# Rows normalised once per tile, the walk in three words, and another opening order in a gated expert kernel

### What does this kernel compute?

```python
def _layernorm(x, axis=-1, eps=1e-05):
    m = jnp.mean(x, axis=axis, keepdims=True)
    v = jnp.var(x, axis=axis, keepdims=True)
    return (x - m) / jnp.sqrt(v + eps)
...
        expert_ids = jnp.minimum(tid // tokens_per_expert, E - 1)
        out = jnp.zeros_like(hidden_states)
        for e in range(E):
            g = jax.nn.silu(jnp.einsum('bsd,fd->bsf', hidden_states, Wg[e]))
            u = jnp.einsum('bsd,fd->bsf', hidden_states, Wu[e])
            y = jnp.einsum('bsf,df->bsd', g * u, Wd[e])
            out = jnp.where((expert_ids == e)[..., None], y, out)
        return out
...
    x = x + jnp.tanh(g_xattn[0]) * _L0_xattn_ref(_layernorm(x, axis=-1), itok_BxS_13_99985, ctx_2048, ctx_2048, ctx_2048)
    x = x + jnp.tanh(g_ffn[0]) * _L0_ffn_ref(_layernorm(x, axis=-1), L0_ffn_gate_w, L0_ffn_up_w, L0_ffn_down_w, L0_ffn_gate_scale, L0_ffn_up_scale, L0_ffn_down_scale)
```

### What was edited?

X is normalised once for each of the 16 tiles, without the mask, and its two f16 parts stay in the storage of the second block's tiles (X2), whose layout changes from groups to tiles; a step reads the parts of its tile there, at an address from a register. The mask moves into the scale with which Y is added (y_step). The walk is three words with two bits for each step in place of one code a step, and all steps of VectorE, ScalarE and GpSimd are written out in place of loops. Three expert matrices are loaded at the start and the fourth after the second and third gather, into places of their own. The sort's one-hot rows are made by 16 small operations in place of 2 large ones, the sort's matmuls come ahead of half of the first expert's transposes, the order is copied ahead of the first expert's scale, and ten matmuls whose result is not used stand ahead of the first tile's transposes.

```diff
-        X2 = sb("X2", [P, GROUPS, 2, KC, TPG, P], F16)
+        X2 = sb("X2", [P, TILES, 2, KC, P], F16)
...
+        def expert_rows(e):
+
+            if e < 2:
+                return cs[:, e]
+            return X2[:, KC * e:KC * e + KC].rearrange("p t a k i -> p t (a k i)").bitcast(F32)
...
-            if isinstance(tile, int):
-                return X2[:, tile // TPG, part, :, tile % TPG, :]
-            return X2[:, ds(tile >> 2, 1), part, :, ds(tile & 3, 1), :].rearrange("p a k b i -> p (a k b) i")
+            return X2[:, tile, part]
+
+        def x_tile(tile, part, k):
+            return X2[:, ds(tile, 1), part, k, :].rearrange("p t i -> p (t i)")
 
...
-                return X2[:, g, part, k, :, :].rearrange("p t i -> p (t i)")
-            return X2[:, ds(g, 1), part, k, :, :].rearrange("p g t i -> p (g t i)")
+                return X2[:, g * TPG:(g + 1) * TPG, part, k, :]
+            return X2[:, ds(g * TPG, TPG), part, k, :]
 
         def slab_slot(n):
-            return n % 2 if first_slab(6) <= n < EARLY else n % 4
...
-        def experts(s, lo, code):
-
-            if lo % 2 == 0:
-                return code & 3, (code >> 2) & 3
-            return (s - ((code >> 4) & 15)) & 3, code & 3
+        def walk_words(engine):
+
+            engine.wait_ge(walk_done, 1)
+            return [None] * WORDS
+
+        def load_word(engine, words, i):
+
+            words[i] = engine.value_load(walk[0:1, i:i + 1], min_val=0, max_val=4 ** PER_WORD - 1)
+
+        def expert_of(words, s):
+            return (words[s // PER_WORD] >> (2 * (s % PER_WORD))) & 3
...
-            sp.dma_start(cs[:, 0], ctx_v[E - 1]).then_inc(ctx_in[0], 16)
-            sp.dma_start(cs[:, 1], ctx_v[E - 2]).then_inc(ctx_in[1], 16)
+            for e in range(E - 1):
+                sp.dma_start(expert_rows(e), ctx_v[E - 1 - e]).then_inc(ctx_in[e], 16)
             sp.dma_start(gx[:], g_xattn.partition_broadcast(P)).then_inc(params_in, 16)
             sp.dma_start(gf[:], g_ffn.partition_broadcast(P)).then_inc(params_in, 16)
             sp.dma_start(gs_rows[:], gate_scale.rearrange("(c p) -> c p", p=P)).then_inc(params_in, 16)
             sp.dma_start(us_rows[:], up_scale.rearrange("(c p) -> c p", p=P)).then_inc(params_in, 16)
-            sp.dma_start(dsc[:], down_scale.partition_broadcast(P)).then_inc(params_in, 16)
+            sp.wait_ge(gathered[1], 32)
+            sp.dma_start(expert_rows(E - 1), ctx_v[0]).then_inc(ctx_in[E - 1], 16)
 
...
-            for e in range(2, E):
-
-                sp.wait_ge(mT_done, KC * (e - 1))
-                sp.wait_ge(ssq_done, e - 1)
-                sp.dma_start(cs[:, e % 2], ctx_v[E - 1 - e]).then_inc(ctx_in[e % 2], 16)
...
-            def step_scalars(s, tile):
-
-                g.tensor_tensor(step_ln[:, ds(s, 1), :], ln_tab[:, ds(tile, 1), 0, :],
...
-            for s in range(6):
-                step(s, s)
-            with pool.Fori(3, 6) as half:
-                step(2 * half, 6)
-                step(2 * half + 1, 7)
-            for s in range(12, STEPS):
+            for s in range(STEPS):
...
-            def normalise(s, tile):
-                act.wait_ge(step_ln_done, s + 1)
-                if isinstance(s, int):
-                    mul, add = step_ln[:, s, 0:1], step_ln[:, s, 1:2]
-                else:
-                    mul, add = (step_ln[:, ds(s, 1), i:i + 1].rearrange("p a i -> p (a i)") for i in range(2))
-                a.activation(xn[:], xs_tile(tile), ACT.Identity, scale=mul, bias=add).then_inc(xn_done, 1)
-
-            def x_high(s):
-                act.wait_ge(xT_done, s + 1)
-                a.activation(xTh[:], XT[:], ACT.Copy, scale=X_SCALE).then_inc(xhi_done, 1)
+            def normalise(tile):
+                act.wait_ge(ln_done, tile + 1)
+                if tile:
+                    act.wait_ge(xT_done, tile)
+                a.activation(xn[:], xs[:, tile, :], ACT.Identity, scale=ln_tab[:, tile, 0, 0:1],
+                             bias=ln_tab[:, tile, 0, 1:2]).then_inc(xn_done, 1)
+
+            def x_high(tile):
+                act.wait_ge(xT_done, tile + 1)
+                a.activation(x2_part(tile, 0), XT[:].rearrange("p (k i) -> p k i", k=KC),
...
             squares(0)
             squares(1)
             expert_high(0, range(KC), MT_FIRST)
-            act.wait_ge(params_in, 80)
+            normalise(0)
+            act.wait_ge(params_in, 64)
             a.activation(tgx[:], gx[:], ACT.Tanh).then_inc(tanh_done, 1)
             a.activation(tgf[:], gf[:], ACT.Tanh).then_inc(tanh_done, 1)
-            normalise(0, 0)
+            x_high(0)
+            squares(2)
+            normalise(1)
             expert_high(1, range(2), MT_SECOND)
-            x_high(0)
-            expert_high(1, range(2, KC), MT_SECOND)
-            squares(2)
-            act.wait_ge(walk_done, 1)
+            words = walk_words(act)
+            load_word(act, words, 0)
 
...
-            for i in range(2):
-                c = slice(i * TILES // 2, (i + 1) * TILES // 2)
-                v.tensor_tensor(row_hot[:, c, :], iota_q[:].unsqueeze(1).to_broadcast([P, TILES // 2, P]),
-                                row_f[:, c].unsqueeze(2).to_broadcast([P, TILES // 2, P]),
-                                ALU.is_equal).then_inc(row_hot_done, 1)
+            for c in range(TILES):
+                ins = v.tensor_scalar(row_hot[:, c, :], iota_q[:], row_f[:, c:c + 1], None, ALU.is_equal)
+                if (c + 1) % (TILES // 2) == 0:
...
+            step_no(v.scalar_tensor_tensor(out=e_of[:, 0:STEPS], in0=step128[:], scalar=bound[:, 2:3], in1=past2[:],
+                                           op0=ALU.is_gt, op1=ALU.add))
+            expert_low(0, [0], MT_FIRST)
+            dve.wait_ge(sort_v, chained[0])
+            step_no(v.scalar_tensor_tensor(out=e_pairs[:], in0=e_of[:, 1::2], scalar=4.0, in1=e_of[:, 0::2],
+                                           op0=ALU.mult, op1=ALU.add))
+            dve.wait_ge(gathered[0], 16)
+            v.bn_stats(stats[:, 0, 0, :], xs[:, 0, :]).then_inc(stats_done, 1)
+            dve.wait_ge(sort_v, chained[0])
+            step_no(v.scalar_tensor_tensor(out=e_quads[:], in0=e_pairs[:, 1::2], scalar=16.0, in1=e_pairs[:, 0::2],
+                                           op0=ALU.mult, op1=ALU.add))
+            dve.wait_ge(stats_done, 1)
+            v.bn_aggr(mv[:, 0, 0, :], stats[:, 0, 0, :]).then_inc(aggregated, 1)
+            dve.wait_ge(sort_v, chained[0])
+            v.tensor_copy(e_words[:, 2:3], e_quads[:, 4:5])
+            step_no(v.scalar_tensor_tensor(out=e_words[:, 0:2], in0=e_quads[:, 1:4:2], scalar=256.0,
+                                           in1=e_quads[:, 0:3:2], op0=ALU.mult, op1=ALU.add))
+            dve.wait_ge(aggregated, 1)
+            prepare(0, 0, 1)
+            dve.wait_ge(sort_v, chained[0])
+            v.tensor_copy(walk[:], e_words[:]).then_inc(walk_done, 1)
+            expert_low(0, range(1, KC), MT_FIRST)
 
             def slab_big(n, slot):
 
...
+            def x1_low(tile):
+                x_low(x2_part(tile, 1), XT[:].rearrange("p (k i) -> p k i", k=KC), x2_part(tile, 0),
+                      xhi_done, tile + 1).then_inc(xlo_done, 1)
...
+            def step_y_scale(s, e):
+
+                dve.wait_ge(ys_done, min(s, E - 1) + 1)
+                if s == 0:
+                    dve.wait_ge(mask_done, 1)
+                v.tensor_tensor(y_step[:, s:s + 1], mask[:, s:s + 1], y_scale[:, ds(e, 1)],
+                                ALU.mult).then_inc(y_step_done, 1)
+
+            def add_expert(s):
+
+                dve.wait_ge(y_step_done, s + 1)
                 dve.wait_ge(y_done, s + 1)
-                if xn_reads is not None:
-                    dve.wait_ge(xn_done, xn_reads)
-                row = xs_tile(tile)
-                v.scalar_tensor_tensor(out=row, in0=Y[:], scalar=y_scale[:, ds(e, 1)], in1=row,
+                dve.wait_ge(xn_done, min(s + 2, TILES))
+                row = xs_tile((s - expert_of(words, s)) & (TILES - 1))
...
-            expert_turn(0, range(KC - 1), MT_FIRST)
-            expert_sum(0)
+            expert_turn(0, range(KC // 2), MT_FIRST)
             pe.wait_ge(tile_tok_done, 1)
             pe.wait_ge(rank_read, 1)
...
-            expert_turn(0, [KC - 1], MT_FIRST)
+            expert_sum(0)
+            expert_turn(0, range(KC // 2, KC), MT_FIRST)
             expert_sum(1)
             expert_turn(1, range(KC), MT_SECOND)
-            pe.wait_ge(params_in, 80)
-            pe.wait_ge(mscale_done, 2)
-            t_.matmul(SMALL[:, 160:160 + IC], gs_rows[:], ident[0:IC, 0:IC], is_transpose=True, start=True, stop=True)
-            t_.matmul(SMALL[:, 176:176 + IC], us_rows[:], ident[0:IC, 0:IC], is_transpose=True, start=True,
-                      stop=True).then_inc(scales_T, 1)
+            for i in range(10):
+                t_.matmul(XT[:], row_hot[:, 0, :], row_hot[:, 0:KC, :].rearrange("p c i -> p (c i)"),
```

(153 more changed lines are left out.)

163 lines of the change are left out of this document (38 added, 125 removed).

### What does the profiler show before the change?

One profiled execution on the slowest core, in us unless ns is written; L12 is line 12 of the kernel. 1 busy time (PEld: TensorE's weight loads), 2 busy tenths in 40 slices (PEclk: granted clock), 3 DMA queues, 4 the chain that ended last, 5 costly groups with the idle time before them and its releaser, 6 DMA issues.

```text
span 430.0 us, 6865 instructions
## 1 busy us (share of the span) xinstructions
PE 390.5 (91%) x1991; PEld 195.8 (46%) x2012; DVE 231.0 (54%) x477; ACT 188.8 (44%) x305; POOL 172.7 (40%) x209
## 2 busy tenths in 40 slices
PE   3259879999998999899999999999999999999991
PEld 3125545565554554444444444444444444444440
DVE  5665789978867778487643522323422225322234
ACT  4446457677777865666342222222222222222220
POOL 3443649854686547799650710000800001600003
PEclk9769999999999999999999999999999999999996
DMA  6582501211112031232100110000100000200002
GB/s 212 181 288 80 148 2 50 73 27 49 50 51 73 27 99 30 70 94 79 26 0 2 50 49 2 0 2 0 73 24 0 0 0 0 99 0 1 2 0 98
DMA packets 10509, 22.67 MB, mean 53 GB/s; under 512 B 1624, under 2 KB 1648, under 8 KB 10480
## 3 DMA queue, kind: packets, MB, share of 16 engines
q1 hardware_dynamic: 7920, 13.92, 10.9%
q0 software_dynamic: 2560, 8.39, 5.7%
HBM read 18.11 MB, written 4.19 MB: 52 GB/s over the span
## 4 chain that ended last, share of the span: by engine, by line
PE 75%; DVE 7%; POOL 5%; DMA 4%; issue 3%; ACT 2%; another core or an unknown queue 1%; DVEq 1%; ACTq 0%; SPq 0%; POOLq 0%
PE bank L1317 35%; PE bank L1233 18%; PE bank L1324 17%; PE bank L1164 5%; POOL w_sum L481 3%; POOL W L484 2%; DMA xs<-in_x,order 1%; DMA cs<-in_ctx 1%; PE bank L1186 1%; DVE Ml L881 1%; DMA ws<-in_L_ffn_up_w 1%; DVE stats L890 1%; DVE w_big L887 1%; DVE xs L1145 1%
## 5 line engine op out<-in xcount | busy, mean ns | idle before, releaser
L1317 PE MATMUL bank<-X,W 128*128 128x512 f16 (+1 forms) x768 | 173.5, 380 | 1.0 <-DVE late_norms L1084 1.0
L1317 PEld LDWEIGHTS bank<-X,W 128*128 128x128 bf16 x768 | 74.9, 98 | 92.0 <-DVE late_norms L1084 2.5
L1095 DVE SCALAR_TENSOR_TENSOR cs<-bank,up_mul,cs 128x512 f32<-128x512 f32 x48 | 36.0, 749 | 108.0 <-PE bank L1317 106.4
L1324 PE MATMUL bank<-W,cs 128*128 128x512 bf16 x355 | 86.3, 379 | 2.9 <-DVE X L907 1.8
L681 ACT ACTIVATE cs<-bank,gate_mul 128x512 f32<-128x512 f32 x48 | 32.9, 684 | 76.6 <-PE bank L1317 76.5
L525 POOL TENSOR_TENSOR xs<-xs,X 128x512 f32<-128x512 f32 x12 | 15.3, 1274 | 121.3 <-DVE X L1142 121.0
L688 ACT ACTIVATE cs<-cs 128x512 f16<-128x512 f32 x47 | 29.5, 628 | 76.0 <-DVE cs L1095 76.0
L1324 PEld LDWEIGHTS bank<-W,cs 128*128 128x128 f16 x376 | 36.5, 98 | 45.2 <-issue 1.8
L1103 DVE TENSOR_TENSOR cs<-cs 128x512 f16<-128x512 f32 x47 | 35.3, 751 | 36.8 <-ACT cs L688 36.8
L481 POOL TENSOR_TENSOR w_sum<-ws,w_big 128x512 f32<-128x512 f32 x36 | 47.4, 1316 | 4.9 <-DVE w_big L887 2.8
L484 POOL TENSOR_TENSOR W<-w_sum,w_big 128x512 bf16<-128x512 f32 (+1 forms) x36 | 47.5, 1319 | 3.4 <-POOL w_sum L481 1.1
(11 more groups left out here) (147 smaller groups left out, 425.1 us busy)
## 6 DMA issues: line engine op xcount, KB each, us to landing
cs<-in_ctx SPq DMA_DIRECT2D x4, 1024.0 KB, 5.6
ws<-in_L_ffn_gate_w SPq DMA_DIRECT2D x12, 256.0 KB
ws<-in_L_ffn_up_w SPq DMA_DIRECT2D x12, 256.0 KB
ws<-in_L_ffn_down_w SPq DMA_DIRECT2D x12, 256.0 KB
dsc<-in_L_ffn_down_scale SPq DMA_DIRECT2D x1, 256.0 KB
xs<-in_x,order POOLq DMA_INDIRECT x16, 5.5
out<-xs,order POOLq DMA_INDIRECT x16, 2.8
ids<-in_itok_BxS SPq DMA_DIRECT2D x1, 8.0 KB, 1.7
```

The lines of the kernel that those rows point to most:

```text
L1095: v.scalar_tensor_tensor(out=fuse[:, c % 2, :], in0=UP[c % 2][:], scalar=up_mul[:, c:c + 1], in1=sg[:, c % 2, :], op0=ALU.mult, op1=ALU.mu ...
L1317: ins = t_.matmul(dst[c % 2][:], w, x2_group(g, part, k), start=(k == 0 and part == 0), stop=(k == KC - 1 and part == 1))
L1324: ins = t_.matmul(ACC[t][:], fuse_part(g, c, part)[:, t * P:(t + 1) * P], W8[:, down_slab(c), :], start=(c == 0 and part == 0), stop=(c == ...
```

### How fast was the old version?

| what | value |
|---|---|
| time, median of 3 (lowest to highest) | 430.21 us (429.41 to 431.01) |
| time of the profiled execution, its span | 431.71 us, 430.0 us |
| TensorE busy over the span | 390.5 us (91%) |
| TensorE busy, us 0 to 10, 10 to 20, 20 to 30 | 3.35, 2.21, 4.41 us |
| TensorE busy, us 30 to 40, 40 to 50, 50 to 60 | 9.47, 8.64, 7.54 us |
| TensorE busy, us 80 to 120 and 140 to 160 | 40.0 and 20.0 us |
| VectorE busy, us 20 to 30, 30 to 40, 40 to 50, 50 to 60 | 8.04, 3.18, 8.89, 7.57 us |
| granted TensorE clock, us 10 to 20, 20 to 30, 30 to 40 | 0.86, 0.67, 0.79 of full speed |
| granted TensorE clock, us 40 to 200 | 1.00 |

### What happened to the run time?

The edit saved 1.4% of the run time.

The changed kernel took 424.0 us (median of 5 runs, 422.70 to 427.73) against 430.21 us: 6.2 us less. The ratio is 0.9862, interval 0.9836 to 0.9889. The execution whose trace is read here is the slowest of the five (427.73 us, span 426.0 us); the others had spans of 421.0 to 422.3 us and a mean granted clock of 0.985 to 0.989 in place of 0.980. So this trace shows a gain of 4.0 us against that of the kernel before, and the other 2 us of the medians' 6.2 have to be looked for in what differs from run to run.

A forecast was written before the change was run, and what follows sets the result against it. TensorE was taken to set the pace from about us 60 and to wait before. Opening terms of 3.5, 1.5, 0.4 and 1.5 made 7 us, 6.5 kept: 430.2 - 6.5 - 1.3 = 422.4; predicted 422.0 us, range 416.5 to 427.0.

The forecast's parts named there:

- The loads of the walk: Ahead of the first product: one word loaded in place of eleven codes takes back about 3.5 us of TensorE's idle stretch.
- Gathers 1.5 us earlier: In the opening: finer one-hot operations and the new order of matmuls bring the gathers about 1.5 us forward.
- The first normalisation 0.4 us shorter without the mask: In the opening: the first normalisation no longer passes through the mask, which saves another 0.4 us.
- Ten idle matmuls: Ahead of the first turn: may give back up to 2.5 us of the slow first product, may delay the turn; counted 1.5 us.
- Steps 1 to 3 keep most of the lead: After the opening: VectorE idles through most of us 30 to 35, new small operations cost about 1 us; 6.5 of 7 us kept.
- Three turns fewer: In the saturated steps: 16 turns of x in place of 19, each 0.43 us, save 1.3 us.
- The way to the other side: Register work or feed-forward operands in four pieces stretch matmuls: 5% on 768 is 8 us, about 433 us; slower given 0.05.
- the warm-up: The ten matmuls with unused results ahead of the first tile's turn, meant to speed the first product; counted at 1.5 us.

### Why was the prediction right and where it missed?

The prediction was 422.0 us, from 416.5 to 427.0 us, faster; measured were 424.0 us, 6.2 us less where 8.2 were forecast (its own sum gives 422.4 us, and it does not say where the other 0.4 us come from). The main cause of the outcome is that the first product starts 5.9 us earlier (23.0 in place of 28.9 us), for two reasons that were each put back alone. With eleven loads of the walk ahead of the first product again, the kernel took 428.5 us (4.5 more); with the third expert matrix loaded beside the first gathers again, 427.1 us (3.1 more); with both, 430.6 us, against 429.8 us of the kernel before. From the turn of step 3's h to the end another 2.0 to 2.6 us are gained, and what else is new in the opening gives about 3 us back, by the difference between these numbers.

- **The loads of the walk, counted at 3.5 us: right.** The 3.9 us in which TensorE sat with its operands ready were the end of a row of loads that start 0.64 us apart, from 21.2 us on (the trace shows ten of the eleven). Ten loads put back stretched the time from the first tile's turn to its product by 3.9 us and cost 4.5 us, as the clock fell in the wait.
- **Gathers 1.5 us earlier, by finer one-hot operations and the new order of matmuls: the reason was wrong.** The sixteen small operations took 3.11 us where two took 2.78, and the order was copied 0.42 us earlier. The rows came 3.15 us earlier, in the main because the third matrix, 1 MB, had been loaded by then: 3.5 us from the gather's issue to the statistics, 6.2 us before, and 5.7 us with that load alone put back beside the gathers. The diff showed the load moving, and the prediction gave it no term. It was worth 3.1 us. The Trainium skill (DMA: Bandwidth & Descriptors, Queues, rings and completion order) says that each DMA engine takes turns, packet by packet, between the queues that it has work for; these times agree with such a sharing, though no run here shows the single turns.
- **The first normalisation 0.4 us shorter without the mask: right, and a little smaller.** From the mean and variance (second line of prep) to the normalisation it was 1.38 us before (18.36 to 19.74) and 1.11 us after (15.13 to 16.24).
- **Ten idle matmuls, counted at 1.5 us: missed.** The first product did take 2.8 us in place of 5.1. But the turn of the first tile, whose rows were normalised at 17.05, started at 20.51, behind the idle matmuls. Without them the kernel took 424.2 us, no difference that these runs show: the first product ended at 24.1 us without them, and at 24.0 and 24.1 us in two traces where they took 2.3 us. The Trainium skill (TensorE: Matmul & The Clock Gate, Part 1) says that the throttled state is the default and activity releases it; the trace agrees, as most of the ten stand 0.43 us apart (by their weight loads from 17.40 to 19.53), which is half speed (they stand 0.21 us apart behind that), in a stretch for which the profile still gives a granted clock of 1.00.
- **Steps 1 to 3 keep most of the lead, counted at 0.5 us lost: this is the step that failed.** The opening was to keep 6.5 us and kept about 3.6 to 4.2 of the 6.2 us between the medians; in the profiled execution, the slowest of five, 8.2 us of lead became 1.4 us. The prediction leaned on VectorE's idle time (from us 30 to 35 it did nothing in the kernel before), and that was the wrong place to look. In the new order half of expert 1's split waits behind the first silu, so step 1's product waits 2.06 us for its lower part; moving the whole split ahead took the kernel to 422.4 us. And behind such waits the clock is halved in some executions: eight idle matmuls in each of the three waits took the kernel to 422.3 us, with all four runs within 0.2 us, where the changed kernel's five lie 5.0 us apart. Of the 5.8 us by which the two traces differ up to step 3, 4.1 us are this clock, and 1.8 us lie ahead of the first product, where the ten idle matmuls took 3.7 us in one and 2.3 us in the other.
- **Three turns fewer, 1.3 us: right.** Not foreseen were 1.4 us of a step in which a weight slab no longer comes late; why it does not, was not tried alone.
- **The way to the other side, register work or operands in four pieces stretching matmuls: did not happen.** The 768 gate and up matmuls took 379 ns each, 380 before, and a full step takes 6.63 us in both. What may be register work stands only where TensorE has run dry: 0.64 us of idle time ahead of one product at us 75 for which the profile names no other engine, where the kernel before has none on record in that step and 0.28 us ahead of one product at us 70. No run takes it apart.

Too little was counted for the transfers and nothing for the slab that came late, too much for the warm-up and for what the next steps keep. The errors cancelled in part: that the time fell inside the range, 2 us from the forecast, is partly luck.

### What carries over to other kernels?

When a latency stands on the critical path, look at what else uses the transfers in that window; a load moved to where nobody waits was worth 3.1 us here, and ten register loads saved were worth 4.5 us. A lead won at the start is kept only as far as the next product's operands come earlier too, so follow it step by step up to the stretch in which TensorE no longer waits. Where a median moves by less than the spread, look at the clock of each run: idle matmuls that fit into a short wait cost nothing here and showed how much of the spread is the clock, while those that stood in the way of the next turn took back what they gave.

### What was not expected of the hardware?

- Register loads from on-chip memory are on record for 0.30 us each (0.49 us the first) but start 0.64 us apart in a row, and TensorE's queue stood still for them: ten took 6.8 us, of which 3.9 us showed. The Trainium skill (DMA: Bandwidth & Descriptors, Latency and other measured facts) gives a floor of about 600 ns for a tensor_load; the trace agrees by the distance of the starts, not by the time on record for one.
- Waits of 1.9 to 2.1 us were followed by half clock at steps 1 and 3 but not at step 2 of the same execution (43.89, behind 1.94 us); in another trace half clock stood behind idle stretches of 1.20 and 0.64 us. The same ten idle matmuls took 2.3 us in three traces and 3.7 to 4.5 us in three others.
- Sixteen f16 operations of 128x128 took 3.11 us, two of 128x1024 with both operands broadcast took 2.78 us, though both made the same rows.
